# Decoder layer on eight cores: low parts of the expert weights in place of the raw weights, two chunks split in attention, GpSimd idle until the router is done

### Which function is being tuned?

```python
x = x + attn(_layernorm(x))              # 16 heads, 4 K/V heads, D=128, window 128, causal, rotary
x = x + xattn(_layernorm(x), ctx) + mask # matmul of fp8-rounded operands, one scale for the whole tensor
x = x + ffn(_layernorm(x))
# ffn: 32 experts of width 96, top 4 of a softmax router
logits = x @ router_w.T
rw, sel = top_k(softmax(logits), 4); rw = rw / rw.sum(-1)
for e in range(32):                      # every expert on every row, weighted
    w_tok = where(sel == e, rw, 0).sum(-1)
    out += w_tok[:, None] * ((silu(x @ gate[e].T) * (x @ up[e].T)) @ down[e].T)
```

### Which lines change?

The high parts of chunks 0 and 1 get a place of their own where the projection weights were, and all others a place behind them, so that no slot is used twice. The low part of every chunk is written where its raw weights stood. Chunks 0 and 1 are split by ScalarE and GpSimd in turns 14 to 17; chunks 2 to 4 are loaded after the last projection as before, chunks 5 to 7 all at once after the last output projection. GpSimd takes up the low parts of chunks 2 to 7 only when the router's shares stand. DOWN of chunk 1 moves from VectorE to GpSimd. TensorE gets more filler matmuls, whose results nobody reads, in the serial stretch (8, 8, 2 and 8 in place of none, none, none and 6). Empty lines are left out of the diff.

```diff
--- before.py
+++ after.py
@@ -32,8 +32,8 @@
 CHUNK_W = 2 * PART + CB * C
 STAGES = 2
 EARLY_CHUNKS = 2
-LATE_CHUNKS = 5
-SLOTS = 5
+MIDDLE_CHUNKS = 3
+END_CHUNKS = CHUNKS - EARLY_CHUNKS - MIDDLE_CHUNKS
 LN_EPS = 1e-5
 FP8_MAX = 448.0
 AMAX_EPS = 1e-12
@@ -47,7 +47,8 @@
 CTX_AFTER = 9
-WARM_START, WARM_NORMED, WARM_KEY, WARM_THIRD, WARM_ROUTER = 3, 2, 1, 6, 3
+WARM_START, WARM_NORMED, WARM_KEY = 3, 2, 1
+WARM_ROWS, WARM_ROUND, WARM_CROSS, WARM_THIRD, WARM_ROUTER = 8, 8, 2, 8, 3
 OWN = 0
@@ -112,7 +113,7 @@
     GATE, UP, DOWN = 0, 1, 2
     part_cols = {GATE: slice(0, PART), UP: slice(PART, 2 * PART), DOWN: slice(2 * PART, CHUNK_W)}
-    low_on_dve = {(c, DOWN) for c in range(1, CHUNKS)} | {(4, UP)}
+    low_on_dve = {(c, DOWN) for c in range(EARLY_CHUNKS, CHUNKS)} | {(4, UP)}
     with ExitStack() as top:
         def sem(name):
@@ -170,15 +171,22 @@
         ctx_raw = sb(ctx, "ctx_raw", [P, B, CC * C], F32)
         ctx_tmp = sb(ctx, "ctx_tmp", [P, CC * C], F32)
         ctx.close()
-        raw_early = sb(top, "raw_early", [P, EARLY_CHUNKS, CHUNK_W], F32)
+        ctx = ExitStack()
+        raw_early = sb(ctx, "raw_early", [P, EARLY_CHUNKS, CHUNK_W], F32)
+        ctx.close()
+        low_early = sb(top, "low_early", [P, EARLY_CHUNKS, CHUNK_W], F32R)
         ctx = ExitStack()
         proj_hi = sb(ctx, "proj_hi", [P, len(PROJ), 1024], F32R)
         proj_lo = sb(ctx, "proj_lo", [P, len(PROJ), 1024], F32R)
         ctx.close()
-        raw_late = sb(top, "raw_late", [P, LATE_CHUNKS, CHUNK_W], F32)
-        sb(top, "raw_late_rest", [P, 2 * len(PROJ) * 1024 - LATE_CHUNKS * CHUNK_W], F32)
+        high_early = sb(top, "high_early", [P, EARLY_CHUNKS, CHUNK_W], F32R)
+        ctx = ExitStack()
+        raw_middle = sb(ctx, "raw_middle", [P, MIDDLE_CHUNKS, CHUNK_W], F32)
+        ctx.close()
+        low_middle = sb(top, "low_middle", [P, MIDDLE_CHUNKS, CHUNK_W], F32R)
+        sb(top, "middle_rest", [P, 2 * len(PROJ) * 1024 - (EARLY_CHUNKS + MIDDLE_CHUNKS) * CHUNK_W], F32)
         ctx = ExitStack()
@@ -214,9 +222,12 @@
         o_lo = sb(ctx, "o_lo", [P, 2, TPB, REP * W], F32R)
         ctx.close()
+        ctx = ExitStack()
+        raw_end = sb(ctx, "raw_end", [P, END_CHUNKS, CHUNK_W], F32)
+        ctx.close()
         ctx = top
-        chunk_hi = sb(ctx, "chunk_hi", [P, SLOTS, CHUNK_W], F32R)
-        chunk_lo = sb(ctx, "chunk_lo", [P, SLOTS, CHUNK_W], F32R)
+        low_end = sb(ctx, "low_end", [P, END_CHUNKS, CHUNK_W], F32R)
+        high_late = sb(ctx, "high_late", [P, CHUNKS - EARLY_CHUNKS, CHUNK_W], F32R)
         xs = sb(ctx, "xs", [P, C], F32)
         magic = sb(ctx, "magic", [P, C], F32)
         xq = sb(ctx, "xq", [P, C], BF16)
@@ -335,6 +346,7 @@
         router_low = sem("router_low")
         router_top = sem("router_top")
         router_exp = sem("router_exp")
+        shares_ready = sem("shares_ready")
         chunk_high = sem("chunk_high")
@@ -369,17 +381,29 @@
                 return (out_hi, out_lo)[part][:, OUTS.index(name), :]
             return (proj_hi, proj_lo)[part][:, PROJ.index(name), :]
+        def high_chunk(c):
+            return high_early[:, c, :] if c < EARLY_CHUNKS else high_late[:, c - EARLY_CHUNKS, :]
+        def of_three(early, middle, end, c):
+            if c < EARLY_CHUNKS:
+                return early[:, c, :]
+            c -= EARLY_CHUNKS
+            return middle[:, c, :] if c < MIDDLE_CHUNKS else end[:, c - MIDDLE_CHUNKS, :]
         def raw_chunk(c):
-            place = c % (EARLY_CHUNKS + LATE_CHUNKS)
-            return raw_early[:, place, :] if place < EARLY_CHUNKS else raw_late[:, place - EARLY_CHUNKS, :]
+            return of_three(raw_early, raw_middle, raw_end, c)
+        def low_chunk(c):
+            return of_three(low_early, low_middle, low_end, c)
         def low_of_chunk(eng, engine, c, part):
             eng.wait_ge(chunk_high, 3 * c + part + 1)
             cols = part_cols[part]
-            engine.tensor_tensor(chunk_lo[:, c % SLOTS, cols], raw_chunk(c)[:, cols],
-                                 chunk_hi[:, c % SLOTS, cols].bitcast(F32),
+            engine.tensor_tensor(low_chunk(c)[:, cols], raw_chunk(c)[:, cols],
+                                 high_chunk(c)[:, cols].bitcast(F32),
                                  ALU.subtract).then_inc(chunk_low[c][part], 1)
         with nc.Block() as block:
@@ -426,14 +450,11 @@
                     load_chunk(c)
                 sp.wait_ge(proj_full, len(unit_no))
-                for c in range(EARLY_CHUNKS, EARLY_CHUNKS + LATE_CHUNKS):
+                for c in range(EARLY_CHUNKS, EARLY_CHUNKS + MIDDLE_CHUNKS):
                     load_chunk(c)
-                for c in range(EARLY_CHUNKS + LATE_CHUNKS, CHUNKS):
-                    last = c - EARLY_CHUNKS - LATE_CHUNKS
-                    sp.wait_ge(chunk_high, 3 * (last + 1))
-                    for part in (GATE, UP, DOWN):
-                        sp.wait_ge(chunk_low[last][part], 1)
+                sp.wait_ge(out_proj, STEPS)
+                for c in range(EARLY_CHUNKS + MIDDLE_CHUNKS, CHUNKS):
                     load_chunk(c)
                 sp.wait_ge(result_ready, 1)
                 sp.dma_start(out, res[:]).then_inc(stored, 16)
@@ -638,14 +659,17 @@
                         ctx_spread()
+                def keep_warm(times):
+                    for _ in range(times):
+                        nc.tensor.matmul(gate_ps[:, 1, :], high_early[:, 0, 0:P], high_early[:, 0, 0:512],
+                                         start=True, stop=True)
+                pe.wait_ge(chunk_high, 3)
+                keep_warm(WARM_ROWS)
                 pe.wait_ge(rows_ready, 1)
                 nc.tensor.transpose(amax_ps, row_amax_wide[:], ident[:]).then_inc(amax_spread, 1)
-                def keep_warm(times):
-                    for _ in range(times):
-                        nc.tensor.matmul(gate_ps[:, 1, :], chunk_hi[:, 0, 0:P], chunk_hi[:, 0, 0:512],
-                                         start=True, stop=True)
+                keep_warm(WARM_ROUND)
                 pe.wait_ge(late_loaded, 80)
@@ -654,12 +678,12 @@
                 for cc in range(CC):
                     last = nc.tensor.transpose(xqt_ps[:, cc, :], xq[:, cc * P:(cc + 1) * P], ident16[:])
                 last.then_inc(xqt_full, 1)
+                keep_warm(WARM_CROSS)
                 pe.wait_ge(xqt_done, 1)
                 for cc in range(CC):
                     last = nc.tensor.matmul(cross_ps, xqt[:, cc, :], ctx_q[:, cc, :], start=cc == 0, stop=cc == CC - 1)
                 last.then_inc(cross_full, 1)
-                pe.wait_ge(chunk_high, 3)
                 keep_warm(WARM_THIRD)
                 pe.wait_ge(third_ready, 1)
                 for cc in range(CC):
@@ -672,8 +696,8 @@
                     wait(pe, free, c - 1)
                     cols = part_cols[part]
-                    wh, wl = (half[:, c % SLOTS, cols].rearrange("p (a n) -> p a n", a=CC)
-                              for half in (chunk_hi, chunk_lo))
+                    wh, wl = (half[:, cols].rearrange("p (a n) -> p a n", a=CC)
+                              for half in (high_chunk(c), low_chunk(c)))
                     for cc in range(CC):
                         last = mm3(bank[:, c % 2, 0:CI], (x3t_hi[:, cc, :], x3t_lo[:, cc, :]),
                                    (wh[:, cc, :], wl[:, cc, :]), cc == 0, cc == CC - 1)
@@ -692,8 +716,8 @@
                 def down(c):
                     pe.wait_ge(chunk_low[c][DOWN], 1)
                     pe.wait_ge(h_lo_done, c + 1)
-                    wh, wl = (half[:, c % SLOTS, part_cols[DOWN]].rearrange("p (a n) -> p a n", a=CB)
-                              for half in (chunk_hi, chunk_lo))
+                    wh, wl = (half[:, part_cols[DOWN]].rearrange("p (a n) -> p a n", a=CB)
+                              for half in (high_chunk(c), low_chunk(c)))
                     for i in range(CB):
                         cols = slice(i * P, (i + 1) * P)
                         last = mm3(acc[:, 0:C], (h_hi[:, c % 2, cols], h_lo[:, c % 2, cols]), (wh[:, i, :], wl[:, i, :]),
@@ -810,6 +834,20 @@
                         proj(("X", s // HK, t))
+                def high_of_chunk(c, *parts):
+                    act.wait_ge(chunk_loaded[c], 16)
+                    if c < EARLY_CHUNKS:
+                        act.wait_ge(proj_full, len(unit_no))
+                    else:
+                        act.wait_ge(out_proj, STEPS)
+                    for part in parts:
+                        cols = part_cols[part]
+                        nc.scalar.activation(high_chunk(c)[:, cols], raw_chunk(c)[:, cols],
+                                             ACT.Copy).then_inc(chunk_high, 1)
                 split_piece("wk")
                 normed(0, 0)
@@ -878,20 +916,15 @@
                     pt_half(turn - 1, 2)
                     if turn >= 1:
                         normed(turn + 3, 0)
-                def high_of_chunk(c, *parts):
```

(61 more changed lines are left out.)

### Where does the old version spend its time?

How to read it: one execution, slowest core, us unless ns; L and a number is a source line. 1 busy time by engine, 2 the same in 40 slices (tenths; PEclk the granted TensorE clock), 3 DMA queues, 4 the chain that set the end, 5 groups by cost and what they waited for, 6 DMA issues and landing times.

```text
span 302.3 us, 5622 instructions; the slowest of 8 cores (296.3 to 302.3 us)
## 1 busy us (share of the span) xinstructions
PE 263.2 (87%) x1811; PEld 240.6 (80%) x1811; DVE 252.6 (84%) x653; ACT 213.3 (71%) x552; POOL 188.6 (62%) x155
## 2 busy tenths in 40 slices
PE   5669777999999989999999999999999831778996
PEld 2568676789998979999879999999998730577995
DVE  0669969999989999899999989989886377498973
ACT  1387696999996987879589887979783157033761
POOL 0048677675899768498776747677543044790980
PEclk9598899999999999999999999999999985577999
DMA  7784402000020000000080000001992000130000
GB/s 143 256 254 138 140 1 69 2 1 3 10 63 0 2 1 2 1 0 2 7 308 0 3 0 3 0 2 43 304 335 106 0 0 0 17 141 0 0 2 20
DMA packets 4781, 17.99 MB, mean 60 GB/s; under 512 B 912, under 2 KB 1808, under 8 KB 3600
## 3 DMA queue, kind: packets, MB, share of 16 engines
q1 hardware_dynamic: 4752, 17.63, 18.3%
HBM read 17.50 MB, written 0.13 MB: 58 GB/s over the span
## 4 chain that ended last, share of the span: by engine, by line
PE 58%; DVE 27%; issue 6%; ACT 5%; DMA 2%; POOL 0%; DVEq 0%; POOLq 0%
PE proj_ps L448 15%; PE acc_ps L448 12%; PE o_ps L448 8%; PE score_ps L448 5%; PE pt_ps L514 4%; PE acc L448 3%; PE score_ps L501 3%; PE up_ps L448 2%; DVE q_rot L979 2%; PE gate_ps L448 2%; DMA x_res<-x_in 2%; DVE xn L1074 2%; DVE pt_lo L936 2%; DVE q_rot L962 2%; DVE o_lo L936 2%
## 5 line engine op out<-in xcount | busy, mean ns | idle before, releaser
L774 ACT ACTIVATE probs<-probs,row_max 128x128 f32<-128x128 f32 (+1 forms) x128 | 57.2, 450 | 10.8 <-DVE row_max L998 10.1
L1379 POOL TENSOR_TENSOR swap<-swap,sin_sb 128x512 f32<-128x512 f32 x32 | 47.2, 1475 | 13.5 <-ACT swap L747 13.4
L1406 POOL TENSOR_TENSOR probs<-probs,row_inv 128x512 f32<-128x512 f32 (+1 forms) x32 | 47.9, 1499 | 11.7 <-DVE row_inv L1021 11.7
L448 PE MATMUL proj_ps<-xnt_hi,proj_hi 128*128 128x256 f32 x160 | 49.3, 308 | 4.6 <-DVE q_rot L962 2.3
L448 PE MATMUL proj_ps<-xnt_hi,proj_lo 128*128 128x256 f32 x160 | 46.9, 293 | 0.0
L448 PE MATMUL proj_ps<-xnt_lo,proj_hi 128*128 128x256 f32 x160 | 46.8, 293 | 0.0
L448 PEld LDWEIGHTS proj_ps<-xnt_hi,proj_hi 128*128 128x128 f32 x160 | 32.4, 202 | 6.6 <-DVE q_rot L962 2.7
L979 DVE TENSOR_TENSOR q_rot<-q_rot,swap 128x512 f32<-128x512 f32 x32 | 37.3, 1165 | 0.0
L448 PE MATMUL acc_ps<-out_hi,o_hi 128*128 128x256 f32 x124 | 35.0, 282 | 0.0
L448 PE MATMUL acc_ps<-out_lo,o_hi 128*128 128x256 f32 x124 | 34.7, 280 | 0.0
L448 PE MATMUL acc_ps<-out_hi,o_lo 128*128 128x256 f32 x124 | 34.6, 279 | 0.0
(11 more groups left out here) (185 smaller groups left out, 834.4 us busy)
## 6 DMA issues: line engine op xcount, KB each, us to landing
raw_late<-expert_in SPq DMA_DIRECT2D x5, 1152.0 KB, 14.7
raw_early<-expert_in SPq DMA_DIRECT2D x3, 1152.0 KB, 6.8
stage<-wq_in SPq DMA_DIRECT2D x4, 512.0 KB, 5.1
stage<-wo_in SPq DMA_DIRECT2D x4, 512.0 KB, 4.3
x_res<-x_in SPq DMA_DIRECT2D x4, 256.0 KB, 6.7
ctx_raw<-ctx_in SPq DMA_DIRECT2D x1, 1024.0 KB, 8.5
stage<-wk_in SPq DMA_DIRECT2D x1, 512.0 KB, 7.8
stage<-wv_in SPq DMA_DIRECT2D x1, 512.0 KB, 6.4
```

Of the source, the lines that this page charges most:

```text
L448: last = nc.tensor.matmul(dst, a, b_, start=start and n == 0, stop=stop and n == 2, skip_group_check=skip)
L774: last = nc.scalar.activation(p, p, ACT.Exp, bias=row_max[:, s % 2, h, blk:blk + 1], scale=-1.0, accum_out=row_sum[:, s % 2, h, blk:blk + 1])
L1379: nc.gpsimd.tensor_tensor(v, v, sin_sb[:].unsqueeze(1).to_broadcast([P, 2, T]), ALU.mult).then_inc(rope_sin, 1)
L1406: nc.gpsimd.tensor_tensor(p, p, inv, ALU.mult).then_inc(prob_norm, 1)
```

### How long did it take before?

| what | value |
|---|---|
| median of 3 runs (lowest to highest) | 304.42 us (303.97 to 305.09) |
| the profiled execution: its time, the span of its slowest core | 304.04 us, 302.3 us |
| busy share of the span: PE, DVE, ACT, POOL | 87%, 84%, 71%, 62% |
| chain that ended last: PE, DVE, issue, ACT, DMA | 58%, 27%, 6%, 5%, 2% |
| last output projection ends, router's logits ready, shares ready, last add ends | 244.8, 264.4, 272.4, 300.1 us |
| granted TensorE clock, 225 to 245 us, 250 to 255 us, 265 to 270 us | 1.00, 0.50, 0.75 |

### Faster or slower?

Change in run time: -3.1%.

The kernel takes 294.58 us (median of 4 runs, 293.45 to 294.67) against 304.69 us: a ratio of 0.9687, 95% interval [0.9645, 0.9729], 10.1 us less. The profiled execution took 294.56 us; the span of its slowest core, core 7, was 292.8 us.

A forecast was written before the change was run, and what follows sets the result against it. It took a serial chain, mostly VectorE, to bound the end from the last output projection to the router's shares; gains of 14 us less 3, near 11.5 us, gave 292.8 us, 8 times in 10 between 289.5 and 297.5.

The forecast's parts named there:

- The eight steps: VectorE steps between last output projection and router's shares: 0.15 to 0.35 us each, 6.3 us less before logits, 5.5 after.
- The clock, held up by the fillers: Serial stretch ahead of the router's logits: the clock gives about 1.2 us.
- The held clock: Behind the logits, if fillers hold the clock: some 3.5 us from TensorE matmuls of 0.33 us in place of 0.52 us.
- TensorE's wait for the hidden rows: Behind the logits: TensorE gets back a wait of 3.34 us.
- GpSimd's late start: Chunk 2 starts only with the shares; 11 parts of 2.07 us against TensorE's 1.73 us bring back some 2 us of waits.
- Chunk 5 lands 8 us after its issue: First late load, after the output projection: lands perhaps 8 us later; ScalarE copies it ahead of the normalised rows, 0.6 us.
- The copies in the last attention turns: Last attention turns: the copies there may cost 0.5 us.
- The late loads could land together: Last three chunks: chunk 5 some 5 us later, router held up, clock falls, end at 306 us; chance of slower 0.02.

### Why was the prediction right, and where its steps missed?

The main cause of the 10.1 us: VectorE's short steps no longer run beside GpSimd. In the kernel before, on its slowest core, eight steps of the serial stretch between the last output projection and the router's shares took 1.27 to 1.93 us each, while GpSimd was computing low parts of the expert weights; with GpSimd idle there they take 0.17 to 0.41 us, 13.97 us in sum against 2.08 us. With only GpSimd's work put back in that stretch, all else as changed, the kernel took 299.85 us against 294.58 us, and the time from the projection to the logits went from 12.1 back to 18.4 to 19.3 us. With GpSimd idle up to the third norm's scale, but at work in that norm and the router, it took 298.4 us. So both parts of the idle time are needed.

With the fillers of before alone put back it took 295.34 us, so the clock is not the main cause. The run with GpSimd's work put back ahead of the logits stays 4.9 us below the kernel before, which took 304.76 us beside it: GpSimd ran out of work during the router there, and the shares came 3.5 to 4.2 us behind the logits in place of 7.1 to 8.0 us. What splitting two chunks in attention earns was not run by itself, so how much of those 4.9 us is its share stays open.

How one such step looks: in the run with GpSimd's work put back, a rounding step began at 253.01 us, 0.03 us after a low part that took 1.82 us, and took 1.95 us, to 0.16 us behind the end of that part; its twin right behind, with GpSimd done, took 0.29 us. The Trainium skill, "SBUF — State Buffer", section "SBUF: two separate sides", says that VectorE and GpSimd share one pair of ports in SBUF as an exclusive lock: a GpSimd instruction, or a VectorE instruction in a two-port mode or with two SBUF inputs (the latter only against a GpSimd instruction that reads SBUF), holds it to its end if it starts first, and the other is blocked. The trace agrees, with those 1.95 us beside 0.29 us; in which mode the rounding step ran, no run here shows.

Step by step, as forecast and as measured:

- *The eight steps lose about 6.3 us ahead of the logits and 5.5 us behind them.* Right: 6.25 us and 5.64 us by the timelines of the slowest cores. On five other cores of before one of the eight, a cast, was hardly stretched (0.35 to 0.37 us).
- *The clock, held up by the fillers, gives 1.2 us ahead of the logits.* Right in kind, a little large: with the fillers of before alone put back the logits came 0.6 to 1.1 us later.
- *The held clock gives 3.5 us behind the logits, and TensorE's wait for the hidden rows another 3.3 us.* Right in sum for TensorE's own work on the slowest core: when TensorE need not wait for GpSimd's parts, six cores take 28.7 to 28.8 us from the logits to the end, 6.9 us less than the 35.71 us of the slowest core before. Wrong as a gain to the end: in the changed kernel GpSimd sets the end on all cores, and with the fillers of before put back, or on the two cores whose clock was down behind the logits, it is the same 32.7 us. Nor did every core have so much to gain. Two needed 35.7 us behind the logits; five needed 33.5 us, with a router almost as slow (7.1 us to the shares against 8.0), and on one of them, by its chain of waits, GpSimd's low parts ended last already, and not TensorE.
- *GpSimd's late start costs 2 us.* Under-sized, and the main miss. With TensorE multiplying by parts that were ready in place of those it had to wait for, and GpSimd's work unchanged, the kernel took 290.83 us: waiting for GpSimd costs 3.75 us, and 3.9 us from the logits to the end on six cores. The forecast's own figures, eleven parts of 2.07 us where TensorE needs one each 1.73 us, already come to 3.7 us, and no row was given for taking off the rest. A part then took 2.19 us in the mean of the eleven and 2.55 us in the median of the last six, beside VectorE's own low parts, and the start, the parts and the tail lie end to end: 2.5 + 24.1 + 6.1 = 32.7 us.
- *Chunk 5 lands 8 us after its issue and holds ScalarE 0.6 us.* The landing was right (7.83 us on the slowest core); the cost was none. ScalarE ended its copy there at 256.04 us, and the normalised rows were transposed at 256.13 us.
- *The copies in the last attention turns cost 0.5 us.* None: from the issue of the loads of chunks 2 to 4 to the last projection it is 36.7 us before and 36.6 us now, on the slowest cores.
- *The late loads could land together and bring the time to 306 us.* They did not: they landed 7.8, 10.3 and 12.8 us after issue.

The sum was given as near 11.5 us less, for 292.8 us; its terms, 6.3 + 1.2 + 3.3 + 3.5 less 2, 0.6 and 0.5, come to 11.2 us. Measured are 10.1 us less and 294.58 us. The gain forecast behind the logits, 4.8 us, is 3.0 us on the slowest core of before and 0.8 us on five others. That two small costs, 1.1 us, never came made up part of that, which was luck: nothing ties them to GpSimd's pace.

### What carries over to other kernels?

Where VectorE's short SBUF steps form the critical chain, look for instructions of GpSimd beside them: a twin of the same shape that is six times as fast points to it, and keeping GpSimd idle just there can pay even if its work comes later. Then ask what the delayed work will pace: its start, its parts and its tail add up end to end, and here a clock held up behind that point was worth nothing (32.7 us with it and without). Read a gain on several cores, not on the slowest alone, before a wait that ends last there is booked in full.

### What did the runs show of the hardware?

The slowing goes both ways. Groups of GpSimd in the changed kernel, core 7 (busy us, mean ns):

```profile
L405 POOL TENSOR_TENSOR low_end<-raw_end,high_late 128x768 fp32r<-128x768 f32 x6 | 13.7, 2315 | 0.0
L405 POOL TENSOR_TENSOR low_early<-raw_early,high_early 128x768 fp32r<-128x768 f32 x6 | 10.9, 1836 | 0.0
```

and VectorE's timeline of the same core:

```profile
275.51 1.23 DVE L405 TENSOR_TENSOR low_end<-raw_end,high_late 128x768 fp32r<-128x768 f32 x1
...
282.56 0.55 DVE L1372 TENSOR_TENSOR h_lo<-ht_ps,h_hi 128x384 fp32r<-128x384 f32 x1
283.03 2.32 DVE L405 TENSOR_TENSOR low_end<-raw_end,high_late 128x768 fp32r<-128x768 f32 x1
```

The same 128x768 part took GpSimd 1.84 us in the attention turns and 2.32 us in the mean beside VectorE's low parts, and VectorE's own took 1.23 to 2.33 us there, against 0.95 us in the kernel before while GpSimd was idle. VectorE's step on PSUM data (128x384) took 0.54 to 0.56 us in every trace, whatever GpSimd did.

The fillers did not hold the clock on every core: with the same instructions, cores 3 and 6 of the changed kernel show a mean granted clock of 0.79 in the 8 us behind the logits and the other six 1.00.
